# Attention and feed-forward block on one core: the low query parts and the latents by token computed another way

### What does this kernel compute?

```python
def _L0_attn_ref(x_bld, Wq, Wkv_down, Wk_up, Wv_up, Wout):   # x_bld is the layernorm of x
    q_blhd = jnp.einsum('bld,dhk->blhk', x_bld, Wq)           # 16 heads of 64
    latent_bll = jnp.einsum('bld,dc->blc', x_bld, Wkv_down)   # 32 latents
    k_blhd = jnp.einsum('blc,chk->blhk', latent_bll, Wk_up)
    v_blhd = jnp.einsum('blc,chk->blhk', latent_bll, Wv_up)
    attn = jnp.einsum('bqhd,bkhd->bhqk', q_blhd, k_blhd) / jnp.sqrt(...)
    attn = jax.nn.softmax(jnp.where(mask, attn, neg_inf), axis=-1)   # causal
    y_blhd = jnp.einsum('bhqk,bkhd->bqhd', attn, v_blhd)
    return jnp.einsum('bqhd,hdo->bqo', y_blhd, Wout)
x = x + _L0_attn_ref(_layernorm(x), ...)
x = x + _L0_ffn_ref(_layernorm(x), ...)   # 8 experts, top 1, exact gelu
```

### What was edited?

VectorE computes the low queries: it subtracts the high query from the queries in PSUM and writes `q_lo`; the matmuls with the negated identity and ScalarE's second copies go, and VectorE takes on the wait for the earlier stacking. VectorE takes the first maxima of group 1 of batch i+1 ahead of the low latents of batch i+2. The latents by token are selected out of the latent stack by a matmul with `both`, which has an identity in its first and its last 32 rows and zeros between; this matmul and its copy move to where group 1 is weighed.

```diff
--- before.py
+++ after.py
...
@@ -414,19 +415,20 @@
 
                 def high_latents(b, u):
                     act.wait_ge(lat_ready, b + 1)
-                    act.activation(Ls[u][0:KS, :], banks[0][0:KS, 0:L], ACT.Copy)
-                    act.activation(Ln[u][:, :, :].rearrange("p s c -> p (s c)"), banks[0][:, L:L + QT * C],
-                                   ACT.Copy).then_inc(lat_hi_done, 1)
+                    act.activation(Ls[u][0:KS, :], banks[0][0:KS, 0:L], ACT.Copy).then_inc(lat_hi_done, 1)
+
+                def copy_tokens(u):
+
+                    return act.activation(Ln[u][:, :, :].rearrange("p s c -> p (s c)"), banks[0][:, L:L + QT * C], ACT.Copy)
 
                 def high_queries(b, before):
                     if before is not None:
 
                         for t in range(NG):
                             act.wait_ge(q_stacked[before[1]][t], 16 * 3 * (before[0] + 1))
-                    for dst, ready, done in ((q_hi, q_ready, q_hi_done), (q_lo, q_rest, q_lo_done)):
-                        for k in range(2):
-                            act.wait_ge(ready, 2 * b + k + 1)
-                            act.activation(columns(dst, k), banks[1 - k][:, :], ACT.Copy).then_inc(done, 1)
+                    for k in range(2):
+                        act.wait_ge(q_ready, 2 * b + k + 1)
+                        act.activation(columns(q_hi, k), banks[1 - k][:, :], ACT.Copy).then_inc(q_hi_done, 1)
 
                 def stack_m(b, r, u):
 
...
@@ -435,10 +437,12 @@
                         act.dma_start(Qs[u][KS + k:KS + k + 1, :, :].rearrange("o h (s q) -> o (h s) q", q=P).bitcast(F32),
                                      src[:, :].bitcast(F32)).then_inc(m_stacked[u], 16)
 
-                def copy_o(b, t):
+                def copy_o(b, t, tokens=None):
                     act.wait_ge(o_ready, NG * b + t + 1)
                     if later(b, 1):
                         act.wait_ge(on_done, b)
+                    if tokens is not None:
+                        copy_tokens(tokens)
                     act.activation(O[:, t, :], banks[int(t != 1)][:, 0:L], ACT.Copy).then_inc(o_copied, 1)
 
                 def exps(b, t, u):
...
@@ -455,10 +459,14 @@
                 high_latents(0, 0)
                 copy_A()
                 high_queries(0, None)
+                act.wait_ge(ln_ready, 1)
+                copy_tokens(0).then_inc(ln_copied, 1)
                 copy_vo()
                 copy_xT(1)
                 high_latents(1, 1)
                 high_queries(1, (0, 0))
+                act.wait_ge(ln_ready, 2)
+                copy_tokens(1).then_inc(ln_copied, 1)
 
                 def high_x(c, u):
                     act.wait_ge(xT2_ready, c + 1)
...
@@ -486,7 +494,7 @@
                         high_queries(i + 2, turn(r, u, 1))
                     exps(i, 2, u)
                     copy_o(i, 0)
-                    copy_o(i, 1)
+                    copy_o(i, 1, (u + 2) % NBUF if ahead >= 2 else None)
                     exps(i, 3, u)
                     if not ahead:
 
...
@@ -547,11 +555,21 @@
                     dve.tensor_tensor(Ls[u][2 * C:KS, :], banks[0][2 * C:KS, 0:L], Ls[u][2 * C:KS, :].bitcast(F32),
                                       ALU.subtract).then_inc(lat_lo_done, 1)
 
-                def maxima(b, t):
+                def low_queries(b, before):
+
+                    if before is not None:
+                        for t in range(NG):
+                            dve.wait_ge(q_stacked[before[1]][t], 16 * 3 * (before[0] + 1))
+                    for k in range(2):
+                        dve.wait_ge(q_hi_done, 2 * b + k + 1)
+                        dve.tensor_tensor(columns(q_lo, k), banks[1 - k][:, :], columns(q_hi, k).bitcast(F32),
+                                          ALU.subtract).then_inc(q_lo_done, 1)
+
+                def maxima(b, t, some=(0, 1, 2)):
                     bank = query_banks(b, t)
                     if t == 0 and later(b, 1):
                         dve.wait_ge(mT_ready, b)
-                    for a_ in range(3):
+                    for a_ in some:
                         dve.wait_ge(scores_ready, 3 * (NG * b + t) + a_ + 1)
                         dve.sem_inc(maxima_begun, 1)
 
...
@@ -695,7 +713,9 @@
                 dve.tensor_tensor(wlat_lo[:, :, :], thrice, wlat_hi[:, :, :].bitcast(F32), ALU.subtract).then_inc(wlat_done, 1)
                 token_stats(0, 0, 0, FIRST)
                 dve.wait_ge(consts, 1)
-                dve.tensor_scalar(neg_ident[:, :], ident[:, :], -1.0, None, ALU.mult).then_inc(neg_ready, 1)
+                dve.tensor_copy(both[0:C, :], ident[0:C, 0:C])
+                dve.memset(both[C:2 * C, :].bitcast(F32), 0.0)
+                dve.tensor_copy(both[2 * C:KS, :], ident[2 * C:KS, 2 * C:KS]).then_inc(both_ready, 1)
                 dve.wait_ge(rstd_done, 1)
                 normalize(0)
                 normalize(1)
...
@@ -704,10 +724,12 @@
                 dve.wait_ge(A_copied, 1)
                 dve.tensor_tensor(A_lo[:, :, :].rearrange("p h c -> p (h c)"), A_full,
                                   A_hi[:, :, :].rearrange("p h c -> p (h c)").bitcast(F32), ALU.subtract).then_inc(A_lo_done, 1)
+                low_queries(0, None)
                 token_stats(2, 2, SQ, SQ // 2)
                 low_latents(1, 1)
                 token_stats(3, 2, SQ + SQ // 2, SQ // 2)
                 token_stats(4, 3, 2 * SQ, SQ // 2)
+                low_queries(1, (0, 0))
                 dve.wait_ge(rstd_done, 2)
                 normalize(2)
                 dve.wait_ge(consts, 3)
...
@@ -725,12 +747,15 @@
                         invert_sums(i - 1)
                     for t in range(NG):
                         if ahead:
-                            maxima(i + 1, t)
+                            maxima(i + 1, t, (1, 2) if t == 1 and ahead >= 2 else (0, 1, 2))
                         if t == 0 and not later(i, 1):
                             for p in range(3):
                                 late_stats(p)
                         if t == 0 and ahead >= 2:
+                            maxima(i + 1, 1, (0,))
                             low_latents(i + 2, (u + 2) % NBUF)
+                        if t == 1 and ahead >= 2:
+                            low_queries(i + 2, turn(r, u, 1))
                         if t == 1 and ahead == 1:
                             small_weights()
                         if t == 2 and ahead == 2:
...
@@ -822,11 +847,12 @@
                         ins = pe.transpose(banks[0][:, s * P:s * P + P], xn[:, s, :], ident[:, :])
                     ins.then_inc(xT_ready, 1)
 
-                def latents_by_token(b):
-                    pe.wait_ge(xT_copied, b + 1)
+                def latents_by_token(u):
+
                     for s in range(QT):
-                        pe.matmul(banks[0][:, L + s * C:L + s * C + C], xnT[:, s * P:s * P + P], wlat[:, :],
-                                  start=True, stop=True)
+                        ins = pe.matmul(banks[0][:, L + s * C:L + s * C + C], Ls[u][0:KS, s * P:s * P + P], both[:, :],
+                                        start=True, stop=True)
+                    return ins
 
                 def latents(b):
 
...
@@ -845,12 +871,6 @@
                                             w[:, G * t:G * t + G, :].rearrange("p h c -> p (h c)"), xs[:, :],
                                             start=(m == 0 and t % 2 == 0), stop=(m == 2), skip_group_check=True)
                     ins.then_inc(q_ready, 1)
-
-                def queries_rest(b, k):
-
-                    pe.wait_ge(q_hi_done, 2 * b + k + 1)
-                    pe.matmul(banks[1 - k][:, :], neg_ident[:, :], columns(q_hi, k), start=False, stop=True,
-                              skip_group_check=True).then_inc(q_rest, 1)
 
                 def scores(b, t, u, some=(0, 1, 2)):
 
...
@@ -985,33 +1005,31 @@
 
                 transpose_x(0)
                 pe.wait_ge(wlat_done, 1)
-                latents_by_token(0)
                 latents(0)
                 weights_A()
                 pe.wait_ge(A_lo_done, 1)
                 queries(0, 0)
                 pe.wait_ge(lat_lo_done, 1)
                 queries(0, 1)
-                pe.wait_ge(neg_ready, 1)
-                queries_rest(0, 0)
-                queries_rest(0, 1)
+                pe.wait_ge(both_ready, 1)
+                pe.wait_ge(q_lo_done, 2)
+                latents_by_token(0).then_inc(ln_ready, 1)
                 weights_vo()
-                pe.wait_ge(q_lo_done, 2)
+                pe.wait_ge(ln_copied, 1)
                 transpose_x(1)
-                latents_by_token(1)
                 latents(1)
                 queries(1, 0)
                 pe.wait_ge(lat_lo_done, 2)
                 queries(1, 1)
-                queries_rest(1, 0)
-                queries_rest(1, 1)
+                pe.wait_ge(q_lo_done, 4)
+                latents_by_token(1).then_inc(ln_ready, 1)
```

(15 more changed lines are left out.)

### What does the profiler show before the change?

One profiled execution on the slowest core, in us unless ns is written; L12 is line 12 of the kernel. 1 busy time (PEld: TensorE's weight loads), 2 busy tenths in 40 slices (PEclk: granted clock), 3 DMA queues, 4 the chain that ended last, 5 costly groups with the idle time before them and its releaser, 6 DMA issues. The chain is left out here.

```text
span 1021.7 us, 25463 instructions
## 1 busy us (share of the span) xinstructions
PE 967.5 (95%) x7886; PEld 785.7 (77%) x7886; DVE 765.4 (75%) x3211; ACT 673.3 (66%) x1053; POOL 522.5 (51%) x483
## 2 busy tenths in 40 slices
PE   5499999999999999999999977999999999999997
PEld 4478788777778787787778755888888888888886
DVE  4688877787878788787778775677777777777775
ACT  3146456565656566565656555688888888888886
POOL 2138757575766667575757646433333333333330
PEclk9579989999999999999999988899999999999999
DMA  9634545444454635454454510000000000000000
GB/s 274 149 76 117 128 106 129 118 118 120 116 130 107 143 105 137 113 122 119 118 121 118 136 44 21 1 11 11 11 10 21 10 10 10 10 10 10 11 11 21
DMA packets 55152, 80.57 MB, mean 79 GB/s; under 512 B 9828, under 2 KB 40580, under 8 KB 55108
## 3 DMA queue, kind: packets, MB, share of 16 engines
q1 hardware_dynamic: 51892, 78.96, 30.7%
q10 hardware_dynamic: 3216, 1.07, 0.4%
HBM read 7.64 MB, written 4.19 MB: 12 GB/s over the span
## 5 line engine op out<-in xcount | busy, mean ns | idle before, releaser
L563 DVE CUSTOM_DVE_ANT_0 scores_q<-scores_q,mask 128x128 f32<-128x128 f32 x1008 | 323.3, 392 | 38.2 <-PE scores_q L868 29.9
L655 DVE TENSOR_TENSOR Qstack<-probs,Qstack 128x512 fp32r<-128x512 f32 x256 | 176.8, 691 | 91.9 <-ACT probs L511 90.5
L963 PE MATMUL bank<-Qstack 128*128 128x512 f32 x768 | 219.1, 394 | 4.6 <-DVE Qstack L655 4.5
L452 ACT ACTIVATE probs<-scores_k 128x1536 f32<-128x1536 f32 x126 | 183.1, 1453 | 59.0 <-PE scores_k L883 58.3
L328 POOL TENSOR_SCALAR_AFFINE_SELECT probs<-probs 128x512 f32<-128x512 f32 x256 | 158.3, 642 | 54.7 <-ACT probs L452 52.1
L963 PEld LDWEIGHTS bank<-Qstack 128*128 128x128 f32 x768 | 144.2, 189 | 38.6 <-issue 6.3
L509 ACT ACTIVATE Qstack<-scores_q,b_col 128x512 fp32r<-128x512 f32 x192 | 132.3, 689 | 45.0 <-PE scores_q L956 30.0
L563 DVE DVE_READ_ACCUMULATOR2_ANT qmax<- 128x1 f32 x1024 | 141.7, 138 | 0.7
L442 ACT ACTIVATE O<-bank 128x256 f32<-128x256 f32 x128 | 45.9, 382 | 130.1 <-PE bank L897 122.3
L511 ACT ACTIVATE probs<-scores_q,b_col 128x512 f32<-128x512 f32 x192 | 130.8, 681 | 0.0
L956 PE MATMUL scores_q<-q_hi,Qstack 128*128 128x512 f32 x384 | 123.9, 404 | 0.0
(11 more groups left out here) (160 smaller groups left out, 1746.3 us busy)
## 6 DMA issues: line engine op xcount, KB each, us to landing
Qstack<-q_hi SPq DMA_DIRECT2D x256, 128.0 KB, 2.3
Qstack<-q_lo SPq DMA_DIRECT2D x128, 128.0 KB, 2.3
rdb<-rden SPq DMA_DIRECT2D x128, 128.0 KB, 2.1
out<-probs SPq DMA_DIRECT2D x16, 256.0 KB, 2.3
w_raw<-in_L_ffn_w SPq DMA_DIRECT2D x1, 1024.0 KB, 10.8
X<-in_L_attn_x_bld SPq DMA_DIRECT2D x1, 768.0 KB, 6.7
probs<-in_L_attn_Wq SPq DMA_DIRECT2D x1, 512.0 KB, 4.2
probs<-in_L_attn_Wout SPq DMA_DIRECT2D x1, 512.0 KB, 8.0
```

Source lines behind the costliest of these rows:

```text
L452: act.activation(Pr[(NG * u + t) % PR][:, 0:PG], bank[:, :, :].rearrange("p a q -> p (a q)"), ACT.Exp).then_inc(exp_done, 1)
L563: ins = dve.tensor_tensor_reduce(part, part, late, 1.0, MASKED, ALU.add, ALU.max, qmax[:, G * t + j, min(a_, 1):min(a_, 1) + 1])
L655: dve.tensor_tensor(h_lo[k % NH], hid[k % NH], h_hi[k % NH].bitcast(F32), ALU.subtract).then_inc(hlo_done, 1)
L963: ins = pe.matmul(sum_banks[u][:, :], ws[:, k, :], hs[k % NH], start=(k == 0 and m == 0), stop=(k == HC - 1 and m == 2))
```

### What were the times without the change?

| | |
|---|---|
| median of three runs | 1020.22 us |
| profiled execution, its own time | 1023.46 us |
| span of the profile | 1021.7 us |
| TensorE (PE) matmul busy | 967.5 us, 95% |
| TensorE weight loads (PEld) busy | 785.7 us, 77% |
| VectorE (DVE) busy | 765.4 us, 75% |
| ScalarE (ACT) busy | 673.3 us, 66% |
| GpSimd (POOL) busy | 522.5 us, 51% |
| from 200 to 300 us: PE, DVE, ACT, POOL busy | 97.71, 80.27, 60.23, 66.76 us |
| from 600 to 1020 us: PE, DVE, ACT, POOL busy | 406.48, 296.86, 342.65, 150.64 us |
| mean granted clock of TensorE | 0.969 of full |

### What was predicted before the run?

VectorE's maxima were taken to carry most of a step: +0.7 us for subtractions, -0.95 us for a wait, up to 0.36 us returned by the projection, taken as 0.3 us less in 30 steps, 9 us: 1011 us, between 1002 and 1023.

### Faster or slower?

The edit cost 2.6% of the run time.

The kernel after takes 1047.14 us (median of four runs, 1044.82 to 1050.51) against 1020.39 us before in the same series: a ratio of 1.0259, 95% interval 1.0235 to 1.0284. It is slower by 27 us, where 9 us less was forecast.

What follows compares the result with a forecast made beforehand.

Steps and rivals of the forecast that it cites:

- 30 x 0.3 = 9 us less; the head and the feed-forward part stay as they are: Sum over the 30 steps that prepare a batch two ahead: 0.3 us less each, nothing changed elsewhere, 1011 us in all.
- The undisturbed step: A step preparing a batch two ahead, 17.6 us before, was to take 0.3 us less.
- VectorE's subtractions for the low queries: Two added 128x512 subtractions on VectorE in each step, 0.69 us each, 1.4 us together.
- the maxima of group 2: On VectorE, after the second subtraction: these maxima were to begin 0.7 us later in a step.
- the scores of group 3: On TensorE: expected at about 315.4 instead of 315.75 us, before VectorE ends group 2 near 316.35.
- The wait of 0.95 us a step for these scores: VectorE's standstill for the scores of group 3, 0.95 us a step, was to go entirely.
- VectorE's wait for the projection: VectorE's standstill of 0.36 us a step; an earlier end of the projection could return up to all of it.
- the part ahead of the loop: The head of the kernel, before the steady steps: claimed to stay as it is, with no time added or saved.
- The strongest way to the slower side: Weighing and token selection delay group 3's scores; half the 0.95 us wait stays, step 0.2 us longer, about 1026 us; slower: 0.16.

### Why was the prediction wrong?

**The main cause: VectorE waits for its own code at each jump back.** The kernel after has 334 VectorE instructions in the loop over batches, where before had 317, and at the place where this body stands it no longer stays loaded from one pass of the loop to the next. Seven times the jump back waits for loads of 8 KB, VectorE idles 3.6 us instead of 1.3 us ahead of the reciprocal, TensorE runs dry and its granted clock falls to half for 6.8 us. A pass of three steps with both takes 56.2 to 56.7 us instead of 52.8 us. That this is the cause is shown from three sides: the kernel after with 96 idle instructions ahead of an unchanged loop took 1017.8 us instead of 1047.1 us; with four redundant waits a step removed from VectorE (334 to 326 instructions) it took 1010.3 us; and the kernel before, its loop unchanged but moved by 64 idle instructions, took 1043.7 us instead of 1021.0 us, with the same 57 instruction packets as the kernel after, where it had 21.

The Trainium skill, "Runtime: NRT & Kernel Launch", section "Instruction fetch mechanics", says that a taken branch to code outside a window of two 16 KiB pages has to fetch the target before execution goes on. The trace agrees with the stall, 3.6 to 3.9 us from the branch to the next instruction. It differs in the size: these loads are 8,192 bytes each, and here the measurement decides. By the Trainium skill's count in the same section, 512 instructions to 32 KiB, such a load is an estimated 128 instructions; the trace agrees, as the last three loads of a pass come 132 and 126 executed instructions apart.

Four such pieces, with the next one loaded on entering one, fit the kernels before and after and all four variants of them. An estimate from their lengths (317, 334, 326) and starts: all six come out right if the body before begins 31 to 46 instructions into a piece of 128, and the body after then reaches 1 to 16 instructions into its fourth. The number of pieces was not tested by itself.

**The step that failed: "30 x 0.3 = 9 us less; the head and the feed-forward part stay as they are".** That was the forecast's sum: a gain of 0.3 us in each of 30 steps, and nothing for the jump back of the loop. It took a step for its data operations and waits alone; the instructions that the change adds to VectorE's loop, two subtractions a step with their waits and register steps, were priced by their execution and not by their place in the code. Between the third and the 27th reciprocal, the eight passes of the loop, the kernel after needed 446.7 us against 426.2 us: 20.5 us of loss, where the same body moved by 96 instructions needed 413.7 us. So the standstills and the clock behind them cost 33.0 us there and hid a gain of 12.4 us. Of that gain 3.6 us come from the first pass, which took 56.4 us in the profile before and in which the clock had fallen once, for 6.8 us. With the redundant waits gone the loop needed 412.3 us, another 1.4 us less.

**The undisturbed step was read rightly, and its size nearly.** Forecast were 0.3 us less a step; measured 17.21 against 17.59 us, and 51.5 against 52.8 us for three with the redundant waits gone. VectorE's subtractions for the low queries took 687 ns each (0.69 forecast), the maxima of group 2 began 0.71 us later (0.7 forecast), and the scores of group 3 came 0.46 us earlier (0.35 forecast). The wait of 0.95 us a step for these scores, forecast to go, shrank to 3.3/16 = 0.2 us in the kernel after; without the redundant waits none of it was left. VectorE's wait for the projection, which was to return up to 0.36 us, stayed: 6.0/17 = 0.35 us in the same run without the redundant waits.

That the kernel without the redundant waits took 1010.3 us, beside the 1011 us forecast for the change, is in part luck. Between its profile and that of the kernel before, the start adds 2.0 us (third reciprocal at 109.6 against 107.6 us), the loop saves 13.9, of which 3.6 are the first pass, and the stretch behind it saves 1.4; the medians are 10.7 us apart.

**The start was left out of the sum.** The forecast said without a reason that the part ahead of the loop stays as it is. The third reciprocal, with which the loop begins, stands at 113.38 us after and 107.56 us before: 5.8 us more. The low clock at the start lasted 44.4 us and another 3.4 us, instead of 34.1 us. That the new order of the start causes it was tested and fell: with the redundant waits gone and the old order put back, the kernel was not faster than with the new one (1015.0 against 1010.3 us), and the clock was low for 51.2 us at its start. So what sets the length of the low clock stays open. The three steps ahead of the last reciprocal of the attention add 2.7 us (61.59 against 58.89), and the rest returns 2.2 us (0.8 in the two steps behind the loop, 1.4 after that reciprocal), which with 20.5 and 5.8 us makes up the 26.9 us between the two spans.

**The strongest way to the slower side was the wrong one.** The forecast had the weighing and the token selection push back the scores of group 3, for 1026 us. Those scores came earlier.

### What carries over to other kernels?

In a kernel with a hardware loop, count the instructions of each engine's loop body and where it begins before adding to it, waits and register steps included: eight instructions fewer in the body took 34 us off the loop here, more than the whole change was worth. When an engine idles for "issue" ahead of the first operation of a loop body and the instruction queue shows more packets than before, take redundant waits out or move the loop, and judge the change again only then. A short standstill has a second price where TensorE waits on it: look at the granted clock of the step that follows.

### What did the runs show of the hardware?

- A loop body of 317 VectorE instructions ran without an instruction load for 388 us, and the same body 64 instructions further on needed five loads of 8 KB a pass (57 packets against 21 in all).
- In the kernel before moved by 64 instructions, the standstill alone made a pass 1.6 us longer (54.4 against 52.8 us); the fall of the clock behind it added 1.0 to 2.8 us to that.
- In that kernel the granted clock fell to half behind five of the seven standstills (a mean of 0.91 to 0.97 over such a pass against 1.00), in the kernel after behind all seven.
- TensorE's pass is longer than VectorE's, some 564 matmuls before and 552 after with a weight load for each, and no engine but VectorE stopped at the jump back (0.3 us at most from the branch to the next instruction on the others in the kernel after); the other instruction queue, queue 8, has 23 packets before and 22 after, of 16 KB each, and none of them between 167 and 540 us.
